# Rotary products, squares, value products and token shift of a two-layer transformer block done on other engines, in a new order

**Trace summary.** One profiled execution on the slowest core, in us unless ns is written; L12 is line 12 of the kernel. 1 busy time (PEld: TensorE's weight loads), 2 busy tenths in 40 slices (PEclk: granted clock), 3 DMA queues, 4 the chain that ended last, 5 costly groups with the idle time before them and its releaser, 6 DMA issues. The chain is left out here.

```text
span 502.6 us, 8831 instructions; the slowest of 8 cores (494.6 to 502.6 us)
## 1 busy us (share of the span) xinstructions
PE 425.1 (85%) x3259; PEld 296.7 (59%) x3259; DVE 323.9 (64%) x729; ACT 276.6 (55%) x532; POOL 139.2 (28%) x185
## 2 busy tenths in 40 slices
PE   7997999999899999888989858957469987377986
PEld 7336555555455543567878747945347776255875
DVE  5377588999699960175657464636966535995435
ACT  2462578778577879444434244425356645449543
POOL 4349626415302000050000050005752011781000
PEclk9795799999799999989999997985789999679999
DMA  6222525325213200085000000000000000000000
GB/s 96 82 53 54 90 63 112 68 73 126 55 22 67 90 26 1 1 207 162 26 1 2 0 2 0 2 1 1 0 0 1 2 1 1 0 0 1 2 2 21
DMA packets 20956, 19.02 MB, mean 38 GB/s; under 512 B 13199, under 2 KB 18376, under 8 KB 20914
## 3 DMA queue, kind: packets, MB, share of 16 engines
q1 hardware_dynamic: 17202, 12.06, 9.6%
q0 software_dynamic: 3712, 6.41, 6.3%
HBM read 11.84 MB, written 0.79 MB: 25 GB/s over the span
## 5 line engine op out<-in xcount | busy, mean ns | idle before, releaser
L915 DVE TENSOR_REDUCE a1m_maxima<-a1m_side 128x1 f32<-128x512 f32 (+1 forms) x208 | 126.3, 665 | 22.9 <-PE a1m_side L681 22.4
L857 ACT ACTIVATE a1m_probs<-a1m_score 128x1024 f32<-128x1024 f32 (+1 forms) x104 | 106.2, 1024 | 30.7 <-PE a1m_score L744 30.1
L681 PE MATMUL a1m_side<-a_k,a_q 64*128 64x512 f32 (+1 forms) x256 | 77.5, 432 | 2.7 <-DMA a_k<-a_k_lo 2.1
L744 PE MATMUL a1m_score<-a_q,a_k 64*128 64x256 f32 (+1 forms) x416 | 74.4, 313 | 0.0
L775 PE MATMUL a1m_o<-a1m_probs,a_v 128*9 128x256 f32 (+1 forms) x832 | 65.4, 386 | 2.8 <-ACT a1m_oT L864 1.3
L681 PEld LDWEIGHTS a1m_side<-a_k,a_q 64*128 64x128 f32 x256 | 39.7, 196 | 46.4 <-issue 23.8
L744 PEld LDWEIGHTS a1m_score<-a_q,a_k 64*128 64x128 f32 (+1 forms) x416 | 47.3, 185 | 7.9 <-issue 7.8
L2001 ACT ACTIVATE arena<-tr_score,tr_bias_s,tr_q_factor_s 128x128 f32<-128x128 f32 (+1 forms) x64 | 30.2, 509 | 2.8 <-DVE tr_bias_s L2077 2.7
L345 POOL DMA_DIRECT2D a_k<-a_k_hi x28 | 14.3, 519 | 61.0 <-ACT a1m_shift_rows L832 55.9
L1825 POOL TENSOR_TENSOR tr_part_a_s<-tr_qk_rows_s,t_rot_a 128x512 f32<-128x512 f32 x16 | 24.0, 1519 | 18.5 <-ACT tr_qk_rows_s L1987 15.5
L168 POOL MEMSET ln_power<- 128x4 f32 x4 | 0.4, 104 | 95.6 <-POOLq L98 95.5
(11 more groups left out here) (320 smaller groups left out, 930.5 us busy)
## 6 DMA issues: line engine op xcount, KB each, us to landing
arena<-in_L_ffn_W_dram POOLq DMA_DIRECT2D x16, 128.0 KB, 4.1
t_wqkv<-in_L_ffn_wqkv_dram SPq DMA_DIRECT2D x2, 768.0 KB
a_k<-a_k_hi SPq DMA_DIRECT2D x28, 50.0 KB
a_k<-a_k_hi POOLq DMA_DIRECT2D x28, 50.0 KB, 2.5
a_k<-a_k_lo POOLq DMA_DIRECT2D x28, 50.0 KB, 3.3
a_k<-a_k_lo SPq DMA_DIRECT2D x28, 50.0 KB
expert_w<-in_L_ffn_W_dram SPq DMA_DIRECT2D x1, 1364.0 KB, 7.8
a_ctx<-in_ctx_dram SPq DMA_DIRECT2D x2, 576.0 KB
```

Source lines behind the costliest of these rows:

```text
L681: mm = pe.matmul(side[bank][:, j * width:(j + 1) * width], q4[b][rows, h0 // 2 + p, qt * P:(qt + 1) * P], k4[n % SLOTS][rows, p, at:at + w ...
L744: return pe.matmul(score_ps[step % 2][0:n, cols], k4[g % SLOTS][rows, p, t * P:t * P + n], q4[b][rows, h0 // 2 + p, :], start=True, stop=True)
L857: act.activation(probs[step % NPB][0:n, :], score_ps[step % 2][0:n, :], ACT.Exp, scale=float(HD1) ** -0.5).then_inc(probs_done, 1)
L915: dve.tensor_reduce(to, from_, X, ALU.max).then_inc(max_done, 1)
```

**Old kernel.**

| | before |
|---|---|
| three runs, us | 503.49, 506.55, 508.94 (median 506.55) |
| profiled execution, us | 504.41, span 502.6 on its slowest core |
| TensorE busy in the span | 425.1 us (85%) |
| VectorE busy | 323.9 us (64%) |
| ScalarE busy | 276.6 us (55%) |
| GpSimd busy | 139.2 us (28%) |
| first and last work of the transformer in the span | about 341 us to 501 us |

**Reference program.**

```python
def shift_token(t):                       # second half of the features comes from the token before
    t1, t2 = jnp.split(t, 2, axis=-1)
    t2 = jnp.pad(t2, ((0, 0), (1, 0), (0, 0)))[:, :-1]
    return jnp.concatenate([t1, t2], axis=-1)

def _layer(x, wqkv, qs, ksc, wo, lg, lb, w1, b1, w2, b2):
    h = shift_token(x)
    q, k, v = jnp.split(h @ wqkv, 3, axis=-1)           # 8 heads of 64
    q, k, v = (to_heads(q), to_heads(k), to_heads(v))
    q = l2norm(q) * qs
    k = l2norm(k) * ksc
    q, k = rotary_xpos(q, k)                            # q*cos*scale + rotate_half(q)*sin*scale, k with /scale
    o = local_attention(q, k, v)                        # windows of 64 and the window before, softmax(8 q.k)
    x = x + o.transpose(0, 2, 1, 3).reshape(b, n, INNER) @ wo
    h = shift_token(x)
    h = (h - mu) / jnp.sqrt(var + 1e-05) * lg + lb
    a, g = jnp.split(h @ w1 + b1, 2, axis=-1)
    h = a * jax.nn.gelu(g, approximate=False)
    return x + h @ w2 + b2
x = x + jnp.tanh(g_ffn[1]) * _L1_ffn_ref(_layernorm(x, axis=-1), ...)      # two such layers
```

**Modification.** VectorE makes all rotary products, from the projection's PSUM bank, and ScalarE squares from the same bank; the copied rows are gone. ScalarE takes all four copies of turned queries and keys. The value products have the values stationary and leave the attention's result already turned; the reciprocal sums are therefore spread over partitions by products with the identity (`SP`). The token shift is a product with a shifted identity (`next_row`). The factor 8 is folded into the inverse norm. All engines walk a new list with finer units.

```diff
 ORDER4 = """
-    0.A0.0 1.A0.0 0.P.0 0.R.0 1.P.0 0.P.1 1.P.1 0.R.1 0.P.2 0.R.2 1.R.0 0.KK.0 ...
+    0.A.0 1.A.0 0.AH.0 0.AL.0 1.AH.0 0.P.0 1.AL.0 0.P.1 0.Q.0 1.P.0 0.B.0 0.Q.1 0.P.2 1.Q.0 0.N.0 1.P.1 0.Z.0 ...
 # GpSimd
-                    pool.tensor_tensor(by_head(q.part_a[j % 2]), by_head(q.qk_rows[j]),
-                                       w.rot_a[l][:, t, part, :].unsqueeze(1).broadcast_to([P, H4, HD4]), ALU.mult).then_inc(q.e["part_a_done"], 1)
 # VectorE
+                elif what == "B":
+                    part, t = PARTS4[j]
+                    dve.wait_ge(q.e["squared"], 4 * l + j + 1)
...
+                    rows, to = bank("P", j, l, q)[:].rearrange("p (h d) -> p h d", d=HD4), by_head(q.part_b[j % 2])
...
+                    dve.tensor_tensor(by_head(q.part_a[j % 2]), rows, ra, ALU.mult)
                     dve.tensor_tensor(to[:, :, 0:h], rows[:, :, h:HD4], rb[:, :, 0:h], ALU.mult)
+                    dve.tensor_tensor(to[:, :, h:HD4], rows[:, :, 0:h], rb[:, :, h:HD4], ALU.mult).then_inc(q.e["parts_done"], 1)
...
-                    dve.tensor_copy(q.kT[:, :, j * P:(j + 1) * P], src[:].rearrange("p (c q) -> p c q", q=P)).then_inc(q.e["kT_done"], 1)
...
+                    dve.tensor_tensor(q.oT[j][:], bank("V", j, l, q)[:].rearrange("p (c q) -> p c q", q=P), q.spread[j][:],
+                                      ALU.mult).then_inc(q.e["o_done"], 1)
 # ScalarE
-                    act.copy(q.qk_rows[i][:], src[:]).then_inc(q.e["proj_out"], 1)
...
-                    act.activation(q.squares[i % 2][:], q.qk_rows[i][:], ACT.Square).then_inc(q.e["squared"], 1)
+                    act.activation(q.squares[j % 2][:], bank("P", j, l, q)[:], ACT.Square).then_inc(q.e["squared"], 1)
...
+                    act.copy(q.spread[j][:], bank("SP", j, l, q)[:].rearrange("p (c q) -> p c q", q=P)).then_inc(q.e["spread_done"], 1)
 # TensorE
-                                mm = pe.matmul(to[:, h * HD4:(h + 1) * HD4], q.pT[f % 2][:, i * (j + 1) + kt, :],
-                                               q.v[:, kt, h * HD4:(h + 1) * HD4], start=(kt == 0), stop=(kt == j))
-                elif what == "OT":
...
-                        mm = pe.transpose(to[:, p * P:(p + 1) * P], q.o_rows[j][:, p * P:(p + 1) * P], k.ident[:])
+                elif what == "SP":
+                    pe.wait_ge(q.e["rden_done"], TB * l + j + 1)
+                    for c in range(HP):
+                        for half in range(2):
+                            r, h = HD4 * half, 2 * c + half
+                            mm = pe.matmul(to[r:r + HD4, c * P:(c + 1) * P], q.rden[j][:, h:h + 1].broadcast_to([P, HD4]), ident, start=True, stop=True)
+                elif what == "V":
...
+                    for c in range(HP):
+                        for seen in ((P,), (P, WINDOW))[j]:
+                            kt = j if seen == P else 0
+                            for half in range(2):
+                                r, h, at = HD4 * half, 2 * c + half, c * P
...
+                                mm = pe.matmul(to[r:r + HD4, at:at + seen], q.v[:, kt, h * HD4:(h + 1) * HD4], p,
+                                               start=kt == j, stop=kt == 0, skip_group_check=True)
+                elif what == "LH":
...
+                        pe.matmul(to[:, at:at + D // 2], ident, q.x[:, t, low], start=True, stop=True)
+                        mm = pe.matmul(to[:, at + D // 2:at + D], next_row[:, 0:P], q.x[:, t, high], start=True, stop=t == 0, skip_group_check=True)
```

More of the change, by code:

```diff
@@ L1599 @@
[L1599 to L1602, removed]
@@ L1620, with filled_banks @@
+def filled_banks(units):
+    work, score, fills = [], ([], []), {}
+    for what, j, l, i in units:
+        if what == "S":
+            before = score[i][-1:]
+            fills[what, j, l, i] = (len(score[i]), before[0] if before else None)
+            score[i].append((what, j, l))
+        elif what in ENGINE4["PE"]:
+            before = work[-4:-3]
+            fills[what, j, l, i] = (len(work), before[0] if before else None)
+            work.append((what, j, l, i))
+    return fills
 class Transformer:
@@ L1772, in __init__ @@
-                self.oT = [part[:].rearrange("p (c q) -> p c q", q=P) for part in self.part_a]
-                self.h_rows, self.xn = sb("h_rows", [P, TB, D]), sb("xn", [P, TB, D])
+                self.pT.append(sb("pT2", [P, H4, P]))
+                self.spread, self.oT = ([sb(f"{n}{t}", [P, HP, P]) for t in range(TB)] for n in ("spread", "oT"))
+                self.h_rows, self.xn = (self.k_unit[0][:, n * S:(n + 1) * S].rearrange("p (t d) -> p t d", d=D) for n in range(2))
                 self.stats = sb("stats", [P, TB, 6])
-                self.half_sum, self.spread, self.half_var, self.mean, self.var, self.rstd = (
-                    sb(n, [P, TB]) for n in ("half_sum", "spread", "half_var", "mean", "var", "rstd"))
@@ L1777, in __init__ @@
-                self.hnT = sb("hnT", [P, S])
-                self.gelu = [sb(f"gelu{j}", [P, S]) for j in range(FC)]
+                self.half_sum, self.spread_of, self.half_var, self.mean, self.var, self.rstd = (
+                    sb(n, [P, TB]) for n in ("half_sum", "spread_of_halves", "half_var", "mean", "var", "rstd"))
+                self.hnT, *self.gelu = (part[:, n * S:(n + 1) * S] for part in (self.k_unit[1], self.part_a[0]) for n in range(2))
         seqs = [Sequence(i) for i in range(B)]
-        def reader(u, l, q):
-            what, j = u
-            if what == "PT":
-                return q.e[f"pT_done{j % 2}"], FILLS4 * l + j // 2 + 1
[L1787 to L1790, removed]
@@ new lines, in finished, with emptied, bank @@
+        def finished(what, j, l, q):
+            if what == "C":
+                return q.e["copied"], TB * l + j - 3
+            if what == "PC":
+                return q.e[f"pT_done{j % 2}"], FILLS4 * l + j // 2 + 1
+            return q.e[DONE[what]], PER4[what] * l + j + 1
+        def emptied(what, j, l, q):
+            return finished("C" if what == "P" and j >= 4 else LAST_READER4[what], j, l, q)
+        def bank(what, j, l, q):
+            return work[fills[what, j, l, q.i][0] % len(work)]
@@ L1801, in transformer, with full @@
+        def full(what, j, l, q):
+            n = fills[what, j, l, q.i][0] + 1
+            return (q.e["score_full"] if what == "S" else e["work_full"]), n
         block = s.block()
@@ L1835, in unit @@
+            for what, j, l, i in units:
+                q = seqs[i]
+                if what == "K":
+                    part = 1 - j
+                    pool.wait_ge(q.e["clamped"], 2 * l + j + 1)
+                    pool.tensor_tensor(q.inverse[:, part, :], q.norms[:, part, :], w.minus_half[:], ALU.pow).then_inc(q.e["inverse_done"], 1)
                 elif what == "RS":
                     pool.wait_ge(q.e["var_done"], l + 1)
-                    pool.tensor_tensor(q.rstd[:], q.var[:], minus_half[:, 0:TB], ALU.pow).then_inc(q.e["rstd_done"], 1)
@@ new lines, in _ @@
+            for what, j, l, i in units:
+                if what not in ENGINE4["PE"]:
+                    continue
+                q = seqs[i]
+                before = fills[what, j, l, i][1]
+                if what == "S":
+                    to = q.score
+                    if before:
+                        pe.wait_ge(*emptied(*before, q))
+                else:
+                    to = bank(what, j, l, q)
+                    if before:
+                        pe.wait_ge(*emptied(*before[0:3], seqs[before[3]]))
+                if what == "A":
@@ L1878, in unit @@
                 elif what == "S":
                     t = min(j, 1)
-                    pe.wait_ge(q.e["qT_done"], TB * l + t + 1)
-                    pe.wait_ge(q.e["kT_done"], TB * l + t + 1)
-                    if l > 0 or j > 0:
-                        pe.wait_ge(q.e["exp_done"], FILLS4 * l + j)
                     keys, first, per = SEEN4[t], UNSEEN4[t], HALF_HEADS4[t]
+                    pe.wait_ge(*finished("TC", TB + t, l, q))
                     for half in range(2):
-                        pe.matmul(q.score[:, half * BANK:half * BANK + per * keys], ident16[:], mask[:, t, 0:per * keys], start=True, stop=False,
+                        pe.matmul(to[:, half * BANK:half * BANK + per * keys], w.ident16[:], w.mask[:, t, 0:per * keys], start=True, stop=False,
@@ L1887, in unit @@
                                   skip_group_check=True)
-                    for i in range(per):
+                    first_pair = per if j == 2 else 0
+                    for c in range(per):
                         for half in range(2):
-                            at = q.score[:, half * BANK:(half + 1) * BANK]
-                            h = head_at(j, half * per + i)
-                            r = HD4 * half
-                            mm = pe.matmul(at[:, i * keys:(i + 1) * keys], q.qT[r:r + HD4, h // 2, t * P:(t + 1) * P],
```

(129 more changed lines are left out.)

328 lines of the change are left out of this document (100 added, 228 removed).

**Forecast.** Each transformer layer was taken as bound by VectorE while queries and keys are projected and rotated, later by TensorE in the value products. Sum: 506.5 - 7 - 3 - 2 + 1, about 495.5 us, range 486 to 506.

**Outcome.** New time over old: 0.9674, so faster.

| | before | changed |
|---|---|---|
| median of four runs, us | 505.02 | 493.25 |
| ratio of the times, 95% interval | | 0.9674 (0.9597 to 0.9751) |
| transformer, first transposes to gate, median of the 8 cores, us | 159.4 (159.1 to 160.2) | 146.9 (144.5 to 147.8) |
| TensorE busy in it / idle in it, us | 121.3 / 38.5 | 123.0 / 23.9 |
| VectorE busy in it, us | 103.4 | 93.9 |

The kernel is faster by 3.3%. Two of the changed kernel's four runs (496.39 and 520.05 us) fell into a slower state, and all ratios here compare the other runs alone. The transformer's own 12.5 us are the firm part: its length lies within 144.5 to 147.8 us on all cores, and lay within 159.1 to 160.2 before. The stages ahead are untouched, but the transformer began anywhere from 333 to 346 us, so the rest of the 16.5 us that the ratio stands for is not put down to anything.

A forecast was written before the change was run, and what follows sets the result against it.

The forecast's parts named there:

- The relief of VectorE by 10 us in the rotary part: Transformer's rotary part: sums and half products give back up to 4.5 + 11 us, key copies 5.4, first products cost 11.
- The 7 us of it on the path: Of VectorE's relief of about 10 us in the rotary part, 7 us were counted as shortening the path.
- One sequence attends while the other rotates: Layer 1's new order lets one sequence attend while the other still rotates; given as reason for counting 7 us.
- The copy and GpSimd's queue, 3 us: Rotary part: the copy ahead of the products and GpSimd's queue ahead of the inverse norms go, saving 3 us.
- The shorter LayerNorm, 2 us: Token shift by product drops two copies per sequence from the LayerNorm chain, saving 2 us.
- TensorE's net cost of 1 us: Attention: 64 spreading products, 15 us at 118 ns a row, against dropped transposes and possibly overlapping halves; net cost 1 us.
- The other side, 515 us: Halves do not overlap, adding 15 us where TensorE is full; held projection banks eat half the gain; slower by over 1%: 0.12.

**Why the prediction was right in its time and partly wrong in its reasons.**

**The main cause.** The kernel became faster because TensorE waits less, not because it has less to do: in the transformer TensorE is busy for 123.0 us (121.3 before) and idle for 23.9 us (38.5 before). The waiting went with the new list. VectorE's busy time fell from 103.4 to 93.9 us, but the new operations walked in the old list, with the same 93.7 us, took 162.5 us, against 146.9 in the new one and 159.4 before the change, with TensorE idle for 39.4 us. The list gets there only with these operations; with the rotary part alone put back the transformer took 155.1 us. The gain is of the pair.

**Luck in the total.** The forecast was 495.5 us, 11 us less than 506.5, and the transformer became 12.5 us shorter. That the two lie close is in good part luck, since several terms below were mis-sized or left out and the misses nearly cancel.

**The relief of VectorE by 10 us in the rotary part: the step that failed.** The forecast gave back 4.5 us on the sums and 11 us on the half products and charged 11 us for the first products. The charge was right (11.0 us). The give-back was 3.7 us on the sums (14.4 to 10.7) and 8.2 on the half products (21.6 to 13.4), so that the rotary products cost VectorE 36.0 us before and 35.1 after. The rows of before over the whole transformer, core 4:

```profile
L2056 DVE TENSOR_TENSOR tr_rotated_s<-tr_part_a_s,tr_part_b_s 128x512 f32<-128x512 f32 x16 | 14.4, 898 | 0.0
L2049 DVE TENSOR_TENSOR tr_part_b_s<-tr_qk_rows_s,t_rot_b 128x256 f32<-128x256 f32 x16 | 10.9, 684 | 0.0
...
L2048 DVE TENSOR_TENSOR tr_part_b_s<-tr_qk_rows_s,t_rot_b 128x256 f32<-128x256 f32 x16 | 10.7, 670 | 1.5 <-ACT tr_qk_rows_s L1987 1.5
```

The mistake was one of measure: 0.60 us for a sum and 0.34 us for a half product were pieces of the chain of waits, which here run from one start to the next, and were set against mean durations. The sum that began at 438.29 us lasted 0.68 us, and the next operation began at 438.89. The duration without a neighbour is 0.68 and 0.41 us, as the medians of before already say (678 and 412 ns). VectorE's whole relief, 9.5 us, has the forecast's size for another reason: beside the 5.4 us of key copies, which were counted, smaller operations fell by some 3 us (9.5 - 0.9 - 5.4), which were not.

**The 7 us of it on the path: the size came, from the list.** In layer 1 the first scores came 20.1 us after the layer's first transposes (core 7), against 27.4 before (core 4), about the 7 us that the forecast expected on the path. The same operations in the old list took 27.3 us, so the order gave this, not the relief; in layer 0 the new kernel took longer, 27.8 us against 25.8. And such a lead is not won whole at the end: with it taken away, and the overlap of the layers gone in both, the transformer grew by 2.0 us only.

**"One sequence attends while the other rotates": a right mechanism, not priced.** It was named only as a reason to count 7 us of VectorE. Without the overlap of the layers, in which one sequence begins layer 1 while the other is still in layer 0, the transformer took 151.2 us; with the two sequences also in step, 153.2: 6.3 us together, of which the 2.0 are the mechanism as the forecast put it. Another 9.3 us of what the new list is worth to these operations were in no term of the sum; they are put down to the placing of the finer units within a layer, which no run isolates.

**The copy and GpSimd's queue, 3 us: not measured alone.** With the old rotary part in the new list the transformer was 8.2 us longer, but this undoes the relief of VectorE too. Extra GpSimd products that nobody waits for cost 1.7 us, and they kept VectorE as busy (99.0 us) as the old rotary part did (98.4); so VectorE's load by itself does not make the other 6.5 us. What remains is the way through the copy, on which the sum waits for GpSimd's product, and the half products, read from SBUF again, which took 19.6 us in place of 13.4; these two were not separated. The Trainium skill, "SBUF — State Buffer", section "Who interferes with whom", says that a VectorE instruction with at most one SBUF input, outside the 2-port perf modes, does not contend with GpSimd, and one with two does against a GpSimd instruction that reads SBUF. The runs agree: beside GpSimd the products from PSUM took 680 ns (686 alone), the keys' scaling from SBUF 1,079 ns (689 alone).

**The shorter LayerNorm, 2 us: less.** At the end of layer 1, from the start of the last residual addition to the normalisation, it went from 4.58 us (487.46 to 492.04, core 4) to 3.95 us (475.38 to 479.33, core 7), 0.6 us; only this one place was measured.

**TensorE's net cost of 1 us: right in size, by luck.** Busy time rose by 1.7 us. The forecast charged the spreading, took off the attention's transposes and hoped for overlap of the halves. In fact value products and spreading take 20.5 us, where value products and transposes took 27.7: 7.2 us saved, not 1 lost. The products of the token shift, which the sum put at nothing on TensorE, ate most of that (5.4 to 11.7 us). That halves overlap was assumed, and holds: with the halves one after the other the same products took 30.8 us and the transformer 152.9 us. The Trainium skill, "TensorEngine Tiling (Array Packing)", section "Key Properties", says that tiles, here the two 64-column parts of the array, operate independently. The rows agree: a spreading row took 80 ns when the halves alternated and 114 ns when they did not.

**The other side, 515 us, did not come.** This was the way in which the halves would not overlap and projection banks, held until VectorE has read them, would stall TensorE. Projection banks do stall TensorE, which is now released by VectorE's half products, but in the stretch where VectorE sets the pace. The view of waits, changed kernel, core 7 (us in total, times, longest):

```profile
PE tr_work L1877 <- DVE tr_part_b_s L2033: 11.2, 4, 5.5
```

Even with the halves apart the transformer was 6.5 us shorter than before (152.9 us).

**Not settled.** What the value products alone are worth against the old ones: with these put back the transformer took 169.4 us, but at half TensorE clock in parts and with transposes in places that were not tuned. Nor was a finer list for the old operations tried, so how far the list would go without the new operations is open.

**What to carry to other kernels.**

Where engines walk fixed lists in order, judge operations and list together: the same operations took 146.9 or 162.5 us, at the same busy times. Look at the limiting engine's idle time, not at sums of work saved. Do not subtract a piece of the chain of waits from a mean duration: here the one ran from start to start, the other to the end. And do not add up busy times of groups that alternate on TensorE: the four rows of value products summed to 14.7 us and kept it busy for 10.3.

**What the runs showed of the hardware.**

- GpSimd multiplying beside VectorE slowed only VectorE's operations with both operands in SBUF: scaling of the keys from 689 to 1,079 ns, sums from 685 to 742 ns, products from PSUM not (686 and 680 ns).
- Products into alternating halves of the output partitions overlap: 80 ns a row of 128 columns, 114 ns when one half comes after the other; the value products took 10.3 us and 16.2.
- With the old value products in the new list TensorE's granted clock was 0.52 and 0.50 (half of 2.4 GHz) from 480 to 500 us, with TensorE busy for 9.25 and 8.29 of 10 us; ahead of it stood value products of 64 columns and a wait of 1.26 us for a ScalarE copy. What tipped it was not tried.
